# The sums and the low part of B, moved to VectorE inside the first group

## The diff under test

The large sum of B (`sum_B`) is made in step 10 of group 0, after the two M jobs at its start and ahead of its last one. The small sums, their addition (`sum_last_B`) and the low part of B (`lo_B`) are made at the end of group 0, ahead of the Q jobs; before, the sums came after them. The low part of B was made by GpSimd after step 9 of group 1 and is now made by VectorE. GpSimd makes the high part of B after step 7 of group 0, no longer after step 9.

```diff
@@ gpsimd, body
-                    if s == 9 and g == 0:
+                    if s == 7 and g == 0:
                         pool.tensor_copy(B_hi[:, :, :, :], B_raw[:, :, :, :]).then_inc(s_Bh, 1)
-                    if s == 9 and g == 1:
-                        pool.wait_ge(s_bs, 1)
-                        pool.wait_ge(s_Bh, 1)
-                        pool.tensor_tensor(B_lo[:, :, :, :], B_raw[:, :, :, :], B_hi[:, :, :, :].bitcast(F32),
-                                           ALU.subtract).then_inc(s_Bl, 1)
@@ vector
+            def sum_B():
+
+                link(dve.tensor_reduce(B_sum[0:DC, :], B_raw[0:DC, :, :, :].rearrange("p i k d -> p d (i k)"), AX.X,
+                                       ALU.add))
+
+            def sum_last_B():
+
+                for k in range(3):
+                    ins = dve.tensor_reduce(B_rest[k * DT:(k + 1) * DT, :],
+                                            B_raw[DC:P, :, k, :].rearrange("p i d -> p d i"), AX.X, ALU.add)
+                link(ins)
+                dve.tensor_tensor(B_sum[0:DC, :], B_sum[0:DC, :], B_rest[:, :], ALU.add).then_inc(s_bs, 1)
+
+            def lo_B():
+                dve.wait_ge(s_Bh, 1)
+                dve.tensor_tensor(B_lo[:, :, :, :], B_raw[:, :, :, :], B_hi[:, :, :, :].bitcast(F32),
+                                  ALU.subtract).then_inc(s_Bl, 1)
@@ vector, body
-                    elif t == S - 3 and g:
+                    elif t == S - 3:
                         side_jobs(at[t][0])
-                        divide_first(g - 1)
-                        divide_last(g - 1)
+                        if g:
+                            divide_first(g - 1)
+                            divide_last(g - 1)
+                        else:
+                            sum_B()
@@ vector, end of body
                 elif g:
                     late_steps(g - 1)
+                else:
+                    sum_last_B()
+                    lo_B()
                 side_jobs(last[len(last.rstrip("Q")):])
                 if g == NG - 1:
                     early_steps(g)
                     late_steps(g)
-                if g == 0:
-                    link(dve.tensor_reduce(B_sum[0:DC, :], B_raw[0:DC, :, :, :].rearrange("p i k d -> p d (i k)"), AX.X,
-                                           ALU.add))
-                    for k in range(3):
-                        ins = dve.tensor_reduce(B_rest[k * DT:(k + 1) * DT, :],
-                                                B_raw[DC:P, :, k, :].rearrange("p i d -> p d i"), AX.X, ALU.add)
-                    link(ins)
-                    dve.tensor_tensor(B_sum[0:DC, :], B_sum[0:DC, :], B_rest[:, :], ALU.add).then_inc(s_bs, 1)
```

## The computation

```python
x = x + xattn(layernorm(x), ctx_768, Wq, Wk, Wv, Wo, bo)
x = x + ffn(layernorm(x), router_weight, router_bias, gate_w, ...)   # 32 experts, top 4, and shared ones

def xattn(x, context, Wq, Wk, Wv, Wo, bo):
    q, k, v = heads(x @ Wq), heads(context @ Wk), heads(context @ Wv)
    attn = softmax(einsum('bhid,bhjd->bhij', q, k) * SCALE)
    out = einsum('bhij,bhjd->bhid', attn, v)
    return join_heads(out) @ Wo + bo
```

## Baseline

| | before |
|---|---|
| median of three runs | 3180.99 us |
| profiled execution | 3181.69 us, span 3179.9 us |
| mean granted TensorE clock | 0.995 |
| busy TensorE, VectorE, ScalarE, GpSimd | 99%, 79%, 67%, 41% |
| chain that ended last, TensorE's share | 96% |
| the sums of B on VectorE, once (L1389, L1392, L1395) | 2.96 us, three of 1.01 us, 0.29 us |
| the high part of B on GpSimd, once (L543) | 1.47 us at 72.9 us |
| low part of a step's probabilities, 128 x 1024, on VectorE (L1269) | 1.22 us each |

### Profiler output for the unedited kernel

How to read it: one execution, slowest core, us unless ns; L and a number is a source line. 1 busy time by engine, 2 the same in 40 slices (tenths; PEclk the granted TensorE clock), 3 DMA queues, 4 the chain that set the end, 5 groups by cost and what they waited for, 6 DMA issues and landing times.

```text
span 3179.9 us, 39936 instructions
## 1 busy us (share of the span) xinstructions
PE 3141.5 (99%) x14510; PEld 2473.4 (78%) x14510; DVE 2522.5 (79%) x4840; ACT 2127.7 (67%) x2642; POOL 1313.2 (41%) x893
## 2 busy tenths in 40 slices
PE   8999999999999999999999999999999999999999
PEld 6677777777777777777777777777777777777787
DVE  6787888888788888888888878888888888878766
ACT  5566676666766667666676666766667666675555
POOL 4334433344333433334433344333443334235565
PEclk9999999999999999999999999999999999999999
DMA  2000000000000000000000000000000000115553
GB/s 84 10 24 11 27 11 10 24 11 28 11 26 8 27 11 11 25 9 28 11 28 7 27 11 27 12 7 27 11 28 11 23 11 11 51 27 128 114 126 77
DMA packets 52696, 93.13 MB, mean 29 GB/s; under 512 B 23699, under 2 KB 24468, under 8 KB 52116
## 3 DMA queue, kind: packets, MB, share of 16 engines
q1 hardware_dynamic: 52500, 90.58, 10.7%
HBM read 86.88 MB, written 2.88 MB: 28 GB/s over the span
## 4 chain that ended last, share of the span: by engine, by line
PE 96%; DVE 3%; ACT 1%; issue 0%; DMA 0%; POOL 0%; SPq 0%; POOLq 0%; DVEq 0%; ACTq 0%
PE side L606 12%; PE st L666 12%; PE st L668 12%; PE op L686 11%; PE op L679 11%; PE st L671 11%; PE op L682 11%; PE st L814 2%; PE st L816 2%; PE st L815 2%; PE op L694 1%; PE op L697 1%; PE side L599 1%; PE op L814 1%; PE op L816 1%; PE op L815 1%
## 5 line engine op out<-in xcount | busy, mean ns | idle before, releaser
L538 POOL TENSOR_TENSOR p_lo<-p_full,p_hi 128x1024 fp32r<-128x1024 f32 x320 | 795.6, 2486 | 1713.5 <-ACT p_hi L979 1713.5
L1286 DVE TENSOR_REDUCE m_part<-side 128x1 f32<-128x400 f32 x2016 | 1072.0, 568 | 291.6 <-PE side L606 283.0
L974 ACT ACTIVATE p_full<-st 128x1024 f32<-128x1024 f32 x768 | 787.5, 1025 | 458.7 <-PE st L671 386.0
L979 ACT ACTIVATE p_hi<-st 128x1024 fp32r<-128x1024 f32 x768 | 784.3, 1021 | 0.0
L606 PE MATMUL side<-cT_hi,qT_hi 96*128 96x400 f32 x2016 | 577.9, 355 | 0.1
L1269 DVE TENSOR_TENSOR p_lo<-p_full,p_hi 128x1024 fp32r<-128x1024 f32 x448 | 545.2, 1217 | 26.3 <-ACT p_hi L979 25.9
L666 PE MATMUL st<-qT_hi,cT_hi 97*128 97x512 f32 x1664 | 536.6, 403 | 0.6 <-DMA qT_hi<-m_row 0.4
L668 PE MATMUL st<-qT_lo,cT_hi 96*128 96x512 f32 x1664 | 524.2, 396 | 0.0
L606 PEld LDWEIGHTS side<-cT_hi,qT_hi 96*128 96x128 f32 x2016 | 379.9, 188 | 148.9 <-DVE m_part L1286 38.7
L686 PE MATMUL op<-p_lo,v_hi 128*97 128x512 f32 x1536 | 482.1, 395 | 5.9 <-DVE p_lo L1269 5.4
L679 PE MATMUL op<-p_hi,v_hi 128*97 128x512 f32 x1536 | 483.1, 396 | 0.3 <-ACT p_hi L979 0.3
(11 more groups left out here) (182 smaller groups left out, 3291.4 us busy)
## 6 DMA issues: line engine op xcount, KB each, us to landing
w_rep<-w_rows SPq DMA_DIRECT2D x64, 512.0 KB, 6.7
r_rep<-r_rows SPq DMA_DIRECT2D x64, 384.0 KB, 3.2
keys_nat<-in_ctx_keys SPq DMA_DIRECT2D x16, 672.0 KB, 6.0
keys_tur<-in_ctx_turned SPq DMA_DIRECT2D x16, 600.4 KB, 4.8
gud_raw<-in_moe_w SPq DMA_DIRECT2D x2, 1152.0 KB, 9.7
out_x<-x SPq DMA_DIRECT2D x8, 256.0 KB, 2.0
x<-in_x SPq DMA_DIRECT2D x1, 1920.0 KB, 13.6
qT_hi<-m_row SPq DMA_DIRECT2D x64, 4.0 KB
```

Of the source, the lines that this page charges most:

```text
L538: pool.tensor_tensor(p_lo[:, slot(s), :], p_full[:, (g * S + s) % 2, :], p_hi[:, slot(s), :].bitcast(F32), ALU.subtract).then_inc(s_lo_poo ...
L974: act.activation(p_full[0:m, now, :], made, ACT.Exp, scale=SCALE)
L979: act.activation(p_hi[0:m, slot(s), :], made, ACT.Exp, scale=SCALE).then_inc(s_ex, 1)
L1286: dve.tensor_reduce(m_part[:, k % NT, k // NT:k // NT + 1], where[:, 0:MAXW], AX.X, ALU.max).then_inc(s_drain, 1)
```

## On the chip

New time over old: 0.9965, so close to no change.

The changed kernel takes 3171.34 us (median of 7 runs, 3169.04 to 3172.27) against 3181.48 us (median of 7 runs of the kernel before, 3180.12 to 3183.18). The ratio is 0.9965, with a 95% interval from 0.9955 to 0.9974: faster by 0.35%, 10.1 us between the medians.

A forecast was written before the change was run, and what follows sets the result against it. TensorE was taken to bound the kernel, busy 99% of the span. 4.28 + 4.0 + 3.01 + 1.7 = 13.0 us won, 1.5 us charged: 3181.0 - 13.0 + 1.5 = 3169.5 us; range 3165.5 to 3176.

The forecast's parts named there:

- The wait behind the sums: End of group 0: TensorE's 4.28 us wait behind the sums of B goes, with about 4.0 us of clock loss.
- The wait behind the division: Group 1: GpSimd's B_lo subtraction delays VectorE's division; TensorE's 3.01 us wait and 1.7 us of clock loss go.
- The clock's share: Group 1, behind the 3.01 us wait: 5.00 us at a clock of 0.66, 1.7 us to be won.
- The work moved into group 0: Group 0: waits from the moved sums and B_lo, and the clock they cost, charged at 1.5 us.
- The turning of the maxima: Group 0, after the large sum is put ahead of the last maximum: about 0.5 us late.
- The maxima after the queries: After the queries' low part, itself some 2 us late: the next maxima perhaps 0.5 us late.
- VectorE's wait of 4.56 us: End of group 0, VectorE waiting for the queries: small sums, their addition and B_lo, 5.2 us, fall into it.
- The strongest way to a slower time: Large sum and late queries each stop TensorE 3 to 4 us and drop its clock: 3184 us; chance of slower 0.04.

## Review

### Why the prediction was right, and where its terms were off

**The main cause.** The kernel got 10.1 us faster because two waits of TensorE near its start are gone, and with them the lower clock that followed. In the kernel before, the sums of B lay on VectorE between the queries and the low part of the first probabilities of group 1, and TensorE stood for 4.28 us; in group 1, GpSimd's subtraction of 3.50 us stretched VectorE's division from 0.94 to 4.25 us, and TensorE stood for 3.01 us. With the sums moved and the low part of B left on GpSimd the kernel took 3174.8 us, 7.3 us under the kernel before measured beside it; with the sums left and only the low part of B moved to a place on GpSimd where it holds up nothing urgent it took 3178.06 us, 4.7 us under.

So each part is worth something alone, but that the two add up to 12.0 us, near the 10.1 us of both together, is partly luck. At the first projection of outputs, TensorE's first instruction behind both places, the sums alone lead the kernel before by 9.5 us, the low part alone by 5.8 us, and the whole change by 12.0 us. Most of the 3.3 us by which the parts exceed the whole are clock: with the sums alone moved it was 1.00 and not 0.66 over 5.00 us behind the second wait, which stayed (1.7 us), and with the low part alone moved 0.66 and not 0.50 over 8.00 us behind the first, which stayed (1.3 us). In their profiled executions the two kernels lose 2.5 and 1.9 us of these leads again further on, mostly in the mixture of experts.

**The wait behind the sums.** It was forecast that 4.28 us of standing and about 4.0 us of clock would go, 8.3 us. With the sums alone moved the row of the wait is gone and the clock behind it is 1.00. Of the 9.5 us won by the first projection 1.7 us belong to the clock behind the second wait; the other 7.8 us are the forecast 8.3 us less what the sums cost in their new place. The step holds, in mechanism and in size.

**The wait behind the division.** It was forecast that the division waits for GpSimd, and that 3.01 us of standing and 1.7 us of clock would go. The mechanism holds: with the subtraction on GpSimd again the division took 4.25 us and TensorE waited 3.01 us, to a hundredth as before; with the subtraction alone moved behind GpSimd's step 3, the division took 0.94 us, and VectorE's low part of the probabilities of step 4, which met the subtraction in its place, took 5.38 us instead of 1.22 us. The clock's share is not a fixed term: behind the same wait of 3.01 us the window of 5.00 us shows 0.66 in the kernel before and 1.00 in the kernel with the subtraction back on GpSimd, which reached the first projection 2.5 us after the changed kernel and not 3.01 + 1.7 = 4.7 us.

The Trainium skill, "SBUF — State Buffer", section "SBUF: two separate sides", says that VectorE with two operands in SBUF and GpSimd reading SBUF share one pair of ports as an exclusive lock, so that the one that begins first keeps it for its whole instruction. By that rule, the traces agree: GpSimd's 3.50 us began 0.06 us ahead of the division, and 3.44 us of rest plus 0.94 us make 4.38 us, measured 4.25 us. The Trainium skill, "SBUF — State Buffer", section "Who interferes with whom", excepts VectorE instructions with at most one input in SBUF, outside the two-port modes. The trace agrees: two maxima of VectorE, which read PSUM, ran beside the subtraction of 3.51 us and took 1.05 us together, as elsewhere.

**The work moved into group 0.** It was charged with 1.5 us; the trace has about 1.0 us (13.0 us forecast to go, 12.0 us won at the first projection). The turning of the maxima into a row, on TensorE, follows the instruction before it after 0.73 us (76.52 to 77.25 us), against 0.45 us where the large sum does not stand ahead of it (76.51 to 76.96 us with all of the moved work at the end of group 0); that is 0.3 us, not 0.5 us. The maxima after the queries cost some 0.4 us: the pair of multiplications that waits for them takes 0.90 us in place of 0.53 us. The rest is a clash that was not foreseen: the high part of B, moved ahead of the context's pieces on GpSimd, pushes these into VectorE's low part of step 8, which takes 1.70 us in place of 1.22 us, and a pair of multiplications behind it takes 0.93 us in place of 0.52 us. That the small sums and the low part of B fit into VectorE's wait of 4.56 us held: with the large sum put there as well, TensorE stopped for 1.3 us and the first projection came 1.9 us later. The addition of the sums met GpSimd's low part of step 12 there (80.98 to 83.38 us) and took 0.65 us in place of 0.29 us.

**What was missing.** The sum gave 3169.5 us, 1.8 us under the measured 3171.34 us. It took the rest of the kernel as unchanged. In the profiled execution the mixture of experts has two stretches with a clock of 0.79 over 8.00 us where the kernel before had one. One of them stands behind a wait of 2.69 us, behind which the kernel before kept 1.00; the lead over the kernel before falls there from 12.0 to 10.4 us. The fastest run, 3169.04 us, has a mean clock of 0.999 against 0.997 in most. Why the clock falls behind some waits and not others, and whether the change has a part in it, stays open. The strongest way to a slower time, that the moved work stops TensorE for 3 to 4 us twice, did not come: the clock over the stretch from 85.5 to 101 us is 1.00.

### What to carry to other kernels

Where TensorE bounds a kernel, look for the few rows in which it waits at all, and price the stretch at the lower clock behind each as something that may come; work that is done once can be put into a wait that its engine already has. Before a subtraction of two tensors is given to GpSimd, look at what VectorE does in the same microseconds and not only at whether GpSimd has a hole: a subtraction put into a hole of 3.84 us on GpSimd cost TensorE a wait of 4.03 us, because VectorE needed two operands from SBUF in it. A clock loss counts as a chance, not as a fixed sum; so compare two kernels at the first instruction behind the changed place as well as by their whole time.

### What the runs showed of the hardware that was not expected

An instruction of VectorE that was held up by GpSimd also lost to GpSimd's next one: with the subtraction behind GpSimd's step 3, VectorE's low part of step 4 began at 106.20 us, GpSimd's first subtraction ended at 108.20 us, its next began at 108.16 us and ended at 110.50 us, and only 1.08 us after that, at 111.58 us, was VectorE's done, which takes 1.22 us alone. In that kernel the same program fell into two groups of times, five runs at 3176.60 to 3177.67 us and six at 3181.88 to 3185.62 us; that the two groups are the two ways in which this meeting ends is argued from one profile, of a member of the upper group, and not shown for the lower one.

TensorE's clock fell to its lower level of 1.2 GHz behind a wait of 1.79 us in the changed kernel's mixture of experts (granted 0.50 from 2979.30 to 2982.70 us) and stayed at 2.4 GHz behind one of 3.01 us in group 1 with the subtraction back on GpSimd (1.00 from 123.00 to 128.00 us). Behind the same wait of 2.69 us in the mixture of experts it fell in the changed kernel (0.50 from 2934.90 to 2938.30 us) and not in the kernel before (1.00 from 2930.00 to 2960.00 us).
